# First cross attention begun in the drain of the product-key layer; another order in the second latent half

**Profiler page.** How to read it: one execution, slowest core, us unless ns; L and a number is a source line. 1 busy time by engine, 2 the same in 40 slices (tenths; PEclk the granted TensorE clock), 3 DMA queues, 4 the chain that set the end, 5 groups by cost and what they waited for, 6 DMA issues and landing times. The chain is left out here.

```text
span 502.9 us, 11112 instructions
## 1 busy us (share of the span) xinstructions
PE 412.5 (82%) x4322; PEld 275.9 (55%) x4322; DVE 366.8 (73%) x1107; ACT 217.2 (43%) x483; POOL 178.2 (35%) x181
## 2 busy tenths in 40 slices
PE   3575597779979778979999877879879999987986
PEld 1433575446656435757666665546545556664654
DVE  5656895369985579778888699779977868666443
ACT  0173862245544256445564343155535324534512
POOL 4200645334311426935957755656011100001010
PEclk9876799779988899989999799989999999988899
DMA  8800000000000000000000000000100000000000
GB/s 326 366 0 0 3 0 2 1 1 1 4 1 1 1 1 1 3 1 4 1 3 3 1 2 4 0 1 11 36 1 0 2 0 1 1 2 0 1 21 22
DMA packets 5064, 10.45 MB, mean 21 GB/s; under 512 B 530, under 2 KB 3730, under 8 KB 4628
## 3 DMA queue, kind: packets, MB, share of 16 engines
q1 hardware_dynamic: 5012, 9.74, 5.1%
HBM read 9.21 MB, written 0.52 MB: 19 GB/s over the span
## 5 line engine op out<-in xcount | busy, mean ns | idle before, releaser
L1169 PE MATMUL bank<-HT,pack 128*128 128x256 f32 x128 | 41.1, 434 | 10.3 <-ACT KBD L1182 8.2
L1218 POOL TENSOR_TENSOR scratch<-scratch,probs 128x512 f32<-128x512 f32 x28 | 35.3, 1270 | 15.8 <-ACT scratch L1191 15.8
L1169 PEld LDWEIGHTS bank<-HT,pack 128*128 128x128 f32 x128 | 21.7, 203 | 20.0 <-ACT KBD L1182 13.2
L778 ACT ACTIVATE probs<-probs 128x512 f32<-128x512 f32 x32 | 20.2, 631 | 25.8 <-DVE probs L814 25.8
L1288 DVE TENSOR_TENSOR probsT<-bank,probs 128x512 f32<-128x512 f32 x32 | 20.5, 682 | 11.1 <-PE bank L1385 11.1
L1649 POOL TENSOR_SCALAR var_eps<-mean_var 128x4 f32<-128x4 f32 x6 | 1.4, 228 | 72.4 <-DVE mean_var L1639 72.4
L535 PE MATMUL bank<-pack,scratch 128*128 128x128 f32 x128 | 19.6, 301 | 8.3 <-POOL scratch L598 8.3
L1452 POOL TENSOR_TENSOR KT<-KT,KBD 128x512 f32<-128x512 f32 x16 | 16.7, 1043 | 27.0 <-DVE KBD L1277 26.7
L1261 DVE TENSOR_REDUCE rowmax<-bank 128x8 f32<-128x512 f32 x32 | 21.8, 680 | 6.0 <-PE bank L1339 5.8
L1428 ACT COPY probsT<-bank 128x512 f32<-128x512 f32 x32 | 18.7, 585 | 14.4 <-PE bank L1365 14.3
L810 DVE TENSOR_REDUCE rowmax<-bank 128x8 f32<-128x512 f32 x32 | 22.0, 687 | 3.4 <-PE bank L650 2.9
(11 more groups left out here) (363 smaller groups left out, 1108.1 us busy)
## 6 DMA issues: line engine op xcount, KB each, us to landing
pack<-in_pack SPq DMA_DIRECT2D x1, 2048.0 KB, 10.6
pack<-in_pack SPq DMA_DIRECT2D x1, 1736.0 KB, 15.1
pack<-in_pack SPq DMA_DIRECT2D x1, 1163.5 KB, 17.4
pack<-in_pack SPq DMA_DIRECT2D x1, 576.5 KB, 5.0
X<-in_x SPq DMA_DIRECT2D x1, 512.0 KB, 4.1
ctxT<-in_ctxt SPq DMA_DIRECT2D x1, 512.0 KB
pack<-in_pack SPq DMA_DIRECT2D x1, 512.0 KB, 11.4
QT<-in_ctx SPq DMA_DIRECT2D x1, 512.0 KB
```

Of the source, the lines that this page charges most:

```text
L778: a.activation(PB[:, at:at + HALF], PB[:, at:at + HALF], ACT.Exp).then_inc(a_exp, 1)
L1169: ins = pe.matmul(out[:, 0:2 * P], W("e_k" if kind == "K" else "e_q", P * i, P), HT[:, 2 * P * q:2 * P * q + 2 * P], start=True, stop=True)
L1218: g.tensor_tensor(qx[:, q % 2, i].rearrange("p b (s k) -> p b s k", s=2), qs[q_count(n) % 2].rearrange("p (b k) -> p b k", b=4)[:, :, None ...
```

**Timings so far.**

| what | us |
|---|---|
| median of 3 runs (504.37 to 506.93) | 506.18 |
| the profiled execution's own time | 504.67 |
| its span in the profile | 502.9 |
| busy: TensorE / VectorE / ScalarE / GpSimd | 412.5 / 366.8 / 217.2 / 178.2 |

**Reference program.**

```python
x = x + tanh(g_xattn[0]) * L0_xattn(layernorm(x), ctx)
x = x + tanh(g_ffn[0])   * L0_ffn(layernorm(x))          # product-key experts: the layer that drains
x = x + tanh(g_xattn[1]) * L1_xattn(layernorm(x), ctx)   # 16 heads of 8, position bias, softmax with 1 + sum
x = x + tanh(g_ffn[1])   * L1_ffn(layernorm(x))          # 8 attention experts
x = x + tanh(g_xattn[2]) * L2_xattn(layernorm(x), ctx)   # rotary
x = x + tanh(g_ffn[2])   * L2_ffn(layernorm(x))          # 16 SwiGLU experts
x = x + tanh(g_xattn[3]) * L3_xattn(ctx, layernorm(x))   # "latent": latents are the normed x, 2 heads of 64
x = x + tanh(g_ffn[3])   * L3_ffn(layernorm(x))          # ternary weights, relu squared
```

**Patch.**

`LAYERS` is (0, 1): the barrier between the product-key layer and the rest is gone, and the loads of all later weights count on one semaphore. In the product-key layer GpSimd does the product `pw` of tile t - 1 ahead of `second` of tile t. The norm ahead of `cross1` is cut in two halves of four tiles: statistics on VectorE among its last steps, the power on GpSimd, the scaling on ScalarE (with a shift that VectorE computes) in place of VectorE, the second half inside the pipeline of `cross1`. The key projections of the first two tiles run ahead (`keys_ahead`), values are projected before queries, and the bias product `out_bias` moves to step 2 of the pipeline. In the tail the transposes of the second latent half stand ahead of the output product of the first, two idle products there are dropped, the `up3` and `down3` chunks of the first half are spread in single chunks behind the latent steps, and of four idle products before the last transposes two remain. The diff, cut to its core:

```diff
-        LAYERS = (0, 1, 2)
+        LAYERS = (0, 1)
...
+        def half_rstd_pool(g, n, j):
+            half = slice(4 * j, 4 * j + 4)
+            g.wait_ge(var_ready, 2 * n + j + 1)
+            g.tensor_scalar(shifted[:, half], MV[:, half, 1], EPS, None, ALU.add).then_inc(own_pool, 1)
+            g.wait_ge(own_pool, 2 * n + j + 2)
+            g.tensor_tensor(rstd[:, half], shifted[:, half], minus_half[:, 0:4], ALU.pow).then_inc(std_ready, 1)
...
+                if step == TILES:
+                    next_stats_vector(v, o, 0, range(4))
+                elif step == TILES + 1:
+                    next_shift_vector(v, 0)
+                    next_stats_vector(v, o, 1, (4, 5))
+                elif step == TILES + 2:
+                    next_stats_vector(v, o, 1, (6,))
+                elif step == TILES + 3:
+                    next_stats_vector(v, o, 1, (7,))
+
+        def next_stats_vector(v, o, j, tiles):
+            for t in tiles:
+                v.wait_ge(pk_x, t + 1)
+                o.mark(v.bn_stats(STATS[:, t, :], x_tile(t)))
+            if tiles[-1] == 4 * j + 3:
+                o.settle()
+                for t in range(4 * j, 4 * j + 4):
+                    ins = v.bn_aggr(MV[:, t, :], STATS[:, t, :])
+                ins.then_inc(var_ready, 1)
+
+        def next_shift_vector(v, j):
+            half = slice(4 * j, 4 * j + 4)
+            v.wait_ge(std_ready, 4 + j + 1)
+            v.scalar_tensor_tensor(nshift[:, half], MV[:, half, 0], -1.0, rstd[:, half], ALU.mult, ALU.mult)\
+                .then_inc(c1_shift, 1)
+
+        def next_normalise_scalar(a, j):
+            a.wait_ge(c1_shift, j + 1)
+            for t in range(4 * j, 4 * j + 4):
+                a.activation(h_tile(t), x_tile(t), ACT.Identity, bias=nshift[:, t:t + 1], scale=rstd[:, t:t + 1])\
+                    .then_inc(normed, 1)
+
+        def next_turn_tensor(pe, j):
+            for t in range(4 * j, 4 * j + 4):
+                pe.wait_ge(normed, 2 * TILES + t + 1)
+                ins = pe.transpose(bank[4][:, P * (t % 4):P * (t % 4) + P], h_tile(t), ident)
+            ins.then_inc(turned, 1)
+
+        def next_turn_scalar(a, j):
+            a.wait_ge(turned, 4 + j + 1)
+            a.copy(HT[:, HALF * j:HALF * j + HALF], bank[4][:, :]).then_inc(ht_ready, 1)
...
+        def keys_ahead_tensor(pe):
+            pe.wait_ge(in_pack[2], REST)
+            pe.wait_ge(pk_mask, TILES)
+            pe.wait_ge(pk_chosen, TILES)
+            for i in range(AHEAD):
+                pe.matmul(bank[5 + i][:, 0:P], W("a1_k"), CT[:, P * i:P * i + P], start=True, stop=True)\
+                    .then_inc(a_keys, 1)
+
+        def keys_ahead_scalar(a):
+            for i in range(AHEAD):
+                a.wait_ge(a_keys, i + 1)
+                a.copy(KT[:, P * i:P * i + P], bank[5 + i][:, 0:P]).then_inc(a_k, 1)
...
+                if t == TILES - 2:
+                    keys_ahead_tensor(pe)
...
+            next_turn_tensor(pe, 0)
             up(TILES - 1)
...
-                t = step
-                if t < TILES:
-
-                    g.wait_ge(pk_mask, t + 1)
-                    g.wait_ge(pk_chosen, t + 1)
-                    if t >= 2:
-                        g.wait_ge(pk_pw, t - 1)
-                    g.tensor_tensor(second[:, t % 2], mk1[:, t % 2], ex1[:, t % 2], ALU.mult).then_inc(pk_second, 1)
...
                     g.tensor_tensor(pw[:, t % 2], p0nt[:, t][:, :, :, None].to_broadcast(shape),
                                     second[:, t % 2][:, :, None, :].to_broadcast(shape), ALU.mult).then_inc(pk_pw, 1)
-
-        a_proj, a_q, a_k, a_v = sem("a_proj"), sem("a_q"), sem("a_k"), sem("a_v")
+                t = step
+                if t < TILES:
+
+                    g.wait_ge(pk_mask, t + 1)
+                    g.wait_ge(pk_chosen, t + 1)
+                    if t >= 2:
+                        g.wait_ge(pk_pw, t - 1)
+                    g.tensor_tensor(second[:, t % 2], mk1[:, t % 2], ex1[:, t % 2], ALU.mult).then_inc(pk_second, 1)
...
+                if A.biased and s == 3:
+                    next_turn_tensor(pe, 1)
...
-                    else:
-                        pe.wait_ge(ht_ready, A.ht_need + 2)
                     pj = bank[PJ_BANK[g % 2]]
-                    if not A.rope:
+                    if not A.rope and i >= AHEAD:
                         pe.matmul(pj[:, 0:P], W(A.wk), CT[:, P * t:P * t + P], start=True, stop=True)
-                        pe.matmul(pj[:, P:2 * P], W(A.wq), ht(t), start=True, stop=True)
                     for b in range(2):
 
                         src = CT[:, P * t + SEQ * b:P * t + SEQ * b + SEQ]
                         for half in range(2):
                             ins = pe.matmul(pj[SEQ * half:SEQ * half + SEQ, P * (2 + b):P * (3 + b)], src,
                                             W(A.wv), start=True, stop=True)
+                    if not A.rope:
+                        pe.wait_ge(ht_ready, A.ht_need + i // 4 + 1)
+                        ins = pe.matmul(pj[:, P:2 * P], W(A.wq), ht(t), start=True, stop=True)
                     ins.then_inc(a_proj, 1)
+                if A.biased and s == 2:
+                    pe.wait_ge(pk_x, TILES)
+                    out_bias_tensor(pe)
...
+                    out_bias_scalar(a)
+                    next_normalise_scalar(a, 1)
+                elif A.biased and s == 3:
+                    next_turn_scalar(a, 1)
...
+                    if i == 0:
+                        gp.wait_ge(pk_score, TILES)
+                    elif i == 2:
+                        half_rstd_pool(gp, 2, 1)
+                    elif i == 6:
+                        gp.wait_ge(pk_out, TILES)
                     gp.wait_ge(a_k, g + 1)
...
+            latent_scores_vector(v, o, 1)
             square_vector(v, 0, range(2))
-            latent_scores_vector(v, o, 1)
+            latent_out_vector(v, o, 1)
             square_vector(v, 0, range(2, CHUNKS))
-            latent_out_vector(v, o, 1)
+            latent_end_vector(v, o, 1)
             final_vector(v, 0)
-            latent_end_vector(v, o, 1)
             four_normalise(v, B_NORM + 1, x_half(1), h_half(1))
...
+            four_turn(pe, L_NORM + 1, latent_half(1), FREE_BANKS[1][0])
             latent_end_tensor(pe, 0)
-            idle_products_tensor(pe, 5, 2)
-            four_turn(pe, L_NORM + 1, latent_half(1), FREE_BANKS[1][0])
             latent_project_tensor(pe, 1, (0, 1))
             latent_project_tensor(pe, 1, (2, 3))
+            latent_bias_tensor(pe, 1)
             pe.wait_ge(f_x, 2)
             four_turn(pe, B_NORM, h_half(0), Y3_BANK[0])
             latent_turn_tensor(pe, 1)
-            up3_tensor(pe, 0)
+            up3_tensor(pe, 0, (0,))
             latent_scores_tensor(pe, 1)
-            down3_tensor(pe, 0, range(2))
+            up3_tensor(pe, 0, (1, 2))
             latent_probs_tensor(pe, 1)
+            up3_tensor(pe, 0, (3,))
             latent_values_tensor(pe, 1)
-            down3_tensor(pe, 0, range(2, CHUNKS))
-            latent_bias_tensor(pe, 1)
+            down3_tensor(pe, 0, (0,))
             latent_out_turn_tensor(pe, 1)
+            down3_tensor(pe, 0, (1,))
             latent_end_tensor(pe, 1)
-            idle_products_tensor(pe, 5, 4)
+            down3_tensor(pe, 0, (2, 3))
+            pe.wait_ge(b_relu, CHUNKS)
+            idle_products_tensor(pe, 5, 2)
             four_turn(pe, B_NORM + 1, h_half(1), Y3_BANK[1])
-            up3_tensor(pe, 1)
+            up3_tensor(pe, 1, range(CHUNKS))
             down3_tensor(pe, 1, range(CHUNKS))
...
-            up3_scalar(a, 0, range(2))
-            latent_exp_scalar(a, 1)
-            up3_scalar(a, 0, range(2, CHUNKS))
+            up3_scalar(a, 0, (0,))
+            latent_exp_scalar(a, 1, (0,))
+            up3_scalar(a, 0, (1,))
+            latent_exp_scalar(a, 1, (1,))
             latent_probs_scalar(a, 1)
+            up3_scalar(a, 0, (2, 3))
```

More of the change, by code:

```diff
@@ L147, in build @@
         in_small = sem("in_small")
-        in_pack = [sem(f"in_pack_{g}") for g in GROUPS]
+        in_pack = [sem(f"in_pack_{g}") for g in ("first", "second", "rest")]
+        REST = 16 * (len(GROUPS) - 2)
         layer_end = sem("layer_end")
@@ L183, in end_layer @@
             eng.wait_ge(layer_end, 5 * (LAYERS.index(k) + 1))
-        first_use = {0: (0,), 1: (1,), 2: (2, 3, 4, 5, 6, 7)}
+        first_use = {1: (1,)}
         def norm_vector(v, order, src, dst, n, meanwhile=None):
@@ L205, in norm_vector, with norm_pool @@
                         .then_inc(normed, 1)
-        def norm_pool(g, n, twice=False):
-            for j in range(2):
[L210 to L214, removed]
-                else:
-                    g.tensor_scalar(shifted[:, half], MV[:, half, 1], EPS, None, ALU.add).then_inc(own_pool, 1)
-                g.wait_ge(own_pool, 2 * n + j + 2)
-                g.tensor_tensor(rstd[:, half], shifted[:, half], minus_half[:, 0:4], ALU.pow).then_inc(std_ready, 1)
```

(65 more changed lines are left out.)

**Forecast.** In both places the kernel was taken as bound by a chain of dependent steps, not a busy engine. 10 + 2.5 + 4 = 16.5 us off 506.2 gave 489.7; predicted 489.5 us, range 485 to 496.

**Outcome.** Faster: a run takes 3.5% less time than it did.

| | before | after |
|---|---|---|
| median, us | 505.38 (4 runs, 504.37 to 506.93) | 486.51 (4 runs, 486.43 to 491.09) |
| ratio after to before | | 0.9646 (0.9583 to 0.9709) |
| span of the profiled execution, us | 502.9 | 484.6 |
| mean granted clock of TensorE | 0.929 | 0.940 |

The kernel is 3.5% faster: 18.3 us in the two profiled spans. Six points of the traces show where they came from.

What follows compares the result with a forecast made beforehand.

Steps and rivals of the forecast that it cites:

- 11 us at the passage, by leaving 3 of the 14.2 us between the last update by the product-key layer and the first score tile: Passage to first cross attention: only transposes, values, queries, one copy and first scores remain, 3 of 14.2 us; 11 us gained.
- 1 us taken off for the norm and the bias product in the filling pipeline: First cross attention's filling pipeline: second half's norm and bias product mostly hide in VectorE's waits; 1 us deducted.
- the net 10 us: Passage to first cross attention: 11 us gained, less 1 us for steps moved into the pipeline; 10 us in the sum.
- Whatever brings the first score tile forward moves all that follows: Behind the passage the pipeline is VectorE's, 32.55 of 36.6 us busy, so an earlier first score tile moves everything behind.
- 2.5 us from the two idle products ahead of the projections: Second latent half: dropping idle products costing TensorE 3.62 us, counted as 2.5 us because real work warms it at half speed.
- The fear that TensorE would stay at the low clock through the tail: Tail, without idle products: low clock plus extra bias and norm steps stalling first tiles eat both gains; 510 us, slower 0.02.
- 4 us from the order of `up3` and `down3`: Second latent half: three quarters of `up3` leave the chain, 3 us; `down3` chunks and bias product ahead of output turn, 1 us.
- the sum of 16.5 us: Whole kernel: 10 us at the passage, 2.5 us from idle products and 4 us from the chunk order, off 506.2 us.
- two terms of the latent half: Second latent half: 2.5 us from dropping the idle products and 4 us from the new order of `up3` and `down3`.

**Why the prediction was near, and which steps missed.**

The change made the kernel faster by 18.3 us in the profiled spans (ratio 0.9646, 0.9583 to 0.9709); 489.5 us were forecast and 486.51 measured, inside the range of 485 to 496. The cause is two shortened chains, and both were forecast as mechanisms. At the passage from the product-key layer to the first attention with heads, the norm of the first half now runs while the last tiles drain: the first score tile starts at 92.21 us in place of 102.40. With the first half's statistics and transposes put back behind the drain it starts at 99.79, so that 7.6 of the 10.2 us are gone (up to 2.4 of them through TensorE's clock), and the kernel takes 493.6 us. The second latent half shrank by 10.2 us, and with that part of the change alone the kernel took 495.9 us against 506.46 (ratio 0.9788). In the whole time the latent part is the larger: with the passage part alone the kernel took 501.2 us (ratio 0.9882). The two parts alone add up to 3.3%, the whole change measured 3.5%, so the gains add within the noise.

Step by step:

- *11 us at the passage, by leaving 3 of the 14.2 us between the last update by the product-key layer and the first score tile.* It took 3.12 us, so the 3 us were right. But the last update itself came 1.24 us later. The tiny product that gives ScalarE its shift took 1.87 us, because GpSimd was spreading keys beside it, and the transposes that wait for it stand ahead of the last up product. With GpSimd held back until it was done it took 0.16 us, the first score tile came 1.79 us sooner and the kernel took 482.15 us (ratio 0.9524). This was nowhere in the forecast.
- *1 us taken off for the norm and the bias product in the filling pipeline.* This step failed: the second tile follows the first by 5.48 us in the changed kernel and by 5.49 before. Those steps fit into waits. By luck it offset the step above, so that the net 10 us were met by 10.2.
- *Whatever brings the first score tile forward moves all that follows.* This step failed. Of the 10.2 us, 2.7 were gone when the experts began: the stretch up to them took 21.03 us at a granted clock of 0.70, and 18.33 us at 0.86 before. With the passage part alone the trace gains 8.95 us at the first score tile and 6.2 in the span (496.7 us against 502.9), and 5.2 us in the medians.
- *2.5 us from the two idle products ahead of the projections.* The term was too small: the projections start 4.8 us sooner. Before, the idle products, at the low clock, held TensorE for 3.4 us up to the transposes behind them, and these transposes with ScalarE's step took another 1.5 us until the projections began. The forecast counted less than the first, to allow for real work that warms TensorE at half speed, and nothing for the second, although the change moves these transposes ahead. That deduction did not come true: the first 16 matmuls of the projections took 1.09 us in both traces. Put back into the changed kernel, the products delay the projections by 1.7 us, for there they run at the full clock (1.89 us, against 3.62 at the low one). The fear that TensorE would stay at the low clock through the tail did not come true; the stretch from the projections to the output ran at 1.00.
- *4 us from the order of `up3` and `down3`.* Somewhat small: 5.35 us in the two traces, of which 0.9 us is TensorE's clock (the twelve matmuls of the turn, which feed the scores, took 2.82 us before, at a granted clock of 0.51, and 1.86 after, at 1.00). With the old order alone put back the kernel took 491.35 us, 4.8 us more by the medians and 3.4 by the ratios to the kernel before. How these divide between `up3` in front of the scores and `down3` in front of the output turn was not run; in the traces the time from the turn to the scores fell by 3.1 us, those 0.9 included, where 3 were forecast (466.20 to 472.76 before, 453.44 to 456.86 after), and that from the values to the output turn by 2.05 us, where 1 was (479.62 to 483.75, 463.32 to 465.40).

That the sum of 16.5 us came near 18.3 is in part luck: two terms of the latent half, 3.7 us too small together, outweighed the 1.9 us by which the passage fell short (8.1 us left at the tail, where 10 were forecast).

Left open: why the low clock falls longer into the stretch ahead of the experts in the changed kernel. It is not the chance of one execution: in three kernels with the same code up to there the stretch took 21.03, 21.03 and 20.96 us at granted clocks of 0.70 to 0.71, and in a fourth 19.79 us at 0.81. With GpSimd's first key spread begun 0.4 us later it took 17.71 us at 0.88. No run shows what in the order of the passage decides it.

**What to carry to other kernels.**

Where a barrier separates two stages, look for the part of the next stage's preparation that needs only the early tiles, and start it in the drain; here, with the first half's norm put back behind the drain, the missing barrier, the halves and the early keys together kept 2.6 us of the 10.2, at a granted clock of 0.60 in the passage. On an engine that works in order, put the work that the next wait hangs on ahead of filler and cut the filler into pieces that fit the gaps. A gain of several microseconds in front of a dense TensorE stage should be followed through the granted clock of the stages behind it before it is booked whole: here 2.7 of 10.2 us were gone one stage later.

**What the runs showed of the hardware.**

- A VectorE product of 128 x 4 numbers with both inputs in SBUF, the on-chip memory, took 1.87 us beside a running GpSimd product of 1.91 us, and ended with it; alone it took 0.15 us. VectorE instructions with an input in a bank of partial sums ran beside GpSimd at their usual length (the one of 128 x 512 at 99.76 us took 0.69 us, beside a key spread that ran from 99.13 to 101.04). The Trainium skill, page "SBUF — State Buffer", section "Who interferes with whom", says that a VectorE instruction with two SBUF inputs contends with a GpSimd instruction that reads SBUF, and that this contention, over the port pair that the two share, is an exclusive lock. The trace agrees, with 1.87 us against 0.15, and so does the run with the two kept apart (0.16 us).
- The same 29 matmuls of the passage took 3.11 and 3.12 us at the full clock (2.4 GHz) in two kernels, and 5.55 and 5.56 us at the low one (1.2 GHz) in two others, with the same code there in all four. The low level fell into different stretches of kernels that differ only elsewhere. The Trainium skill, page "TensorE: Matmul & The Clock Gate", section "What's actually happening", says that the point of the change varies from run to run because the watch on TensorE's activity runs freely and does not start with the kernel. That is consistent with these runs; none of them isolates it.
